# A recurrent cell over 64 steps: weight differences moved from GpSimd to VectorE, biases loaded by SP, bias operations merged or moved

## The chip, the cores and the metric

The kernel runs on one core of a Trainium2 chip. The metric is the device time in microseconds (us) of one execution; the median of three runs is given. Engines: PE is TensorE, DVE is VectorE, ACT is ScalarE, POOL is GpSimd, SP is the engine that issues most transfers.

## The reference, cut to what matters

A GRU cell is run over 64 steps on a batch of 128, with 512 channels, in float32, and its states are added to the input.

```
def cell(h, x):
    gi = x @ W_ih + b_ih
    gh = h @ W_hh + b_hh
    i_r, i_z, i_n = jnp.split(gi, 3, axis=-1)
    h_r, h_z, h_n = jnp.split(gh, 3, axis=-1)
    r = jax.nn.sigmoid(i_r + h_r)
    z = jax.nn.sigmoid(i_z + h_z)
    n = jnp.tanh(i_n + r * h_n)
    h_new = (1.0 - z) * n + z * h
    return (h_new, h_new)
```

x is (128, 64, 512), both weights are (512, 1536), both biases (1536,).

## The kernel before, in words

**Split products.** Each float32 operand of a product is held as a high part, rounded to float32r by ScalarE (`copy`, line 411), and a low part, which is the operand less its high part. A product is then three matmuls: high by high, high by low, low by high (`products`). VectorE forms the low parts of the weights (`low_piece`, line 639) and of the transposed state (`split_state`, line 657); GpSimd those of the inputs and of their sums (line 540).

**Two steps at a time.** The reset and update gates' input products of two steps are formed together from seven half products, a scheme with sums and differences of the weight blocks. The blocks R11 and R21 are the reset gate's two halves of rows, R12 and R22 the update gate's. Four differences are made once: T1 = R12-R11, T2 = R22-T1, T3 = R22-R12, T4 = R21-T2. On the input side GpSimd forms s12 and s34 per pair of steps (lines 554 to 564), and ScalarE rounds them. The products go into the PSUM banks ps_a, ps_b, ps_c, ps_d, ps_f; ps_in and ps_hn take the new gate's two sums. VectorE joins partial sums in `combine_b` (lines 680 and 682) and `combine_d` (line 687), partly over the buffer `fifth`.

**The start.** SP issues the transfers of the weights as pieces: PR (four of 128x512), PZ0, PZ1 (the update gate), PN0, PN1 (the new gate), PH (six of the state's weights, in the order reset, new, update), and between them x of step 1 and the transposed first state. The last two PH pieces land in the buffers of PN0 and PN1, so that SP waits for their low parts. ScalarE issues x of step 0 and four small transfers of the biases, loads its table, and rounds the pieces in turn. GpSimd blanks two small tiles, fills a selector `pick` (lines 593 to 605), forms the two first low parts of x and then the four differences T1, T3, T2, T4 (line 548). VectorE follows ScalarE piece by piece. PE runs 14 warm-up matmuls on a blank tile (line 348), the products of step 0's reset gate, seven small matmuls that spread the biases over seven banks (`spread_bias`, line 303), then the input products of the steps 0 and 1. ScalarE keeps four of these banks as bias tiles, and GpSimd subtracts one from another (line 622). Steps 0 and 1 form their input products plainly; the scheme with the differences begins with T1 and T2 for the steps 2 and 3, while step 1 waits for its state.

**A step.** PE: state products of reset, new and update gate (`state_step`), after which come input products of later steps. ScalarE: sigmoid of reset (471 or 506), the copy of s12 to its high part (in the first step of a pair, ahead of Tanh), Tanh (476 or 508), sigmoid of update (478 or 514), biases into ps_in and ps_hn, 7 of 16 block moves of the transposed state, its high part. VectorE: `r * h_n` (693), plus ps_in (696), three operations to the new state (703, 706, 708), block transposes and 9 moves (643, 651), the low part, the output sum (716). Each engine's order is written out by hand; nothing reorders it. After two unrolled pairs a loop of 4 steps a turn runs, on every engine.

Of the kernel before, what the change touches and what calls it, by code (L numbers as in the profile page):

```python
# [5 lines left out]
P = 128  # L6
# [3 lines left out]
WARM_UP = 14  # L10
# [4 lines left out]
R11, R21, R22, T1, T2, T3, T4 = range(7)  # L15
# [3 lines left out]
ROWS, LOW_ROWS = 6, 32  # L19


def build(nc, x_t, x_last, cond, cond_t, w_ih, w_hh, b_ih, b_hh, out_t):
# [16 lines left out]
    with ExitStack() as ctx:  # L39
# [6 lines left out]
        def sem(name):  # L46
# [42 lines left out]
        fifth = raw[:, 0, 0, :]  # L89
# [27 lines left out]
                   for n, at in ((T1, RAW11), (T2, RAW22), (T3, RAW12), (T4, RAW21))]  # L117
# [84 lines left out]
        def _(sp):  # L202
            def load_x(t, u):
                sp.dma_start(x_raw[u][:, :], x_t[bass.ds(t, 1), :, :].rearrange("a p n -> p (a n)")
                             ).then_inc(x_loaded[u], 16)
# [5 lines left out]
            def load_piece(n):  # L211
                to, source, _, _ = pieces[n]
                if n in loaded_over:
                    sp.wait_ge(w_lo_ready[loaded_over[n]], 1)
                sp.dma_start(to, rows(source)).then_inc(w_loaded[n], 16)

            for n in PR:
                load_piece(n)
            load_x(1, 1)
# [33 lines left out]
        def _(pe):  # L253
            def add_product(out, a, w, first=False, last=False):
                return nc.tensor.matmul(out[:, :], a, w, start=first, stop=last, skip_group_check=True)  # L255
# [18 lines left out]
            def new_gate_inputs(a_hi, a_lo, t, first=False):  # L274
                if not first:
                    pe.wait_ge(seed_in_ready, t)
                for k, cs in enumerate((k0, k1)):
                    if first:
                        pe.wait_ge(w_lo_ready[(PN0, PN1)[k]], 1)
                    done = half_product(ps_in, a_hi, a_lo, k, wn_hi[:, cs, :], wn_lo[:, cs, :], last=k == 1)  # L280
                done.then_inc(in_sum_ready, 1)
# [24 lines left out]
            def plain_products(out, a_hi, a_lo, factors, first=False):  # L306

                for k, (factor, waits) in enumerate(factors):
                    for n in waits:
                        pe.wait_ge(w_lo_ready[n], 1)  # L310
                    half_product(out, a_hi, a_lo, k, wr_hi[:, factor, :, :], wr_lo[:, factor, :, :], last=k == 1)
# [38 lines left out]
            chunk = [slice(c * P, (c + 1) * P) for c in range(C)]  # L350
            pe.wait_ge(x0_hi_ready, 1)
            for c in range(C):
                factor = (R11, R21)[c // HC]
                pe.wait_ge(w_hi_ready, PR[c] + 1)
                add_product(ps_c, x0_hi[:, chunk[c]], wr_hi[:, factor, c % HC, :], first=c == 0)
                pe.wait_ge(w_lo_ready[PR[c]], 1)
                add_product(ps_c, x0_hi[:, chunk[c]], wr_lo[:, factor, c % HC, :])
            pe.wait_ge(x0_lo_ready, 1)
            for c in range(C):
                add_product(ps_c, x0_lo[:, chunk[c]], wr_hi[:, (R11, R21)[c // HC], c % HC, :])  # L360

            pe.wait_ge(pick_ready, 6)
            pe.wait_ge(bias_hi_ready, 2)
# [5 lines left out]
            pe.wait_ge(x1_lo_ready, 1)  # L369
            plain_products(ps_a[0], x1_hi, x1_lo, ((R11, ()), (R21, ())))  # L370
            plain_products(ps_b, x0_hi, x0_lo, ((R12, (PZ0,)), (R22, (PZ1,))))
            pe.wait_ge(bias_kept, 4)
            new_gate_inputs(x0_hi, x0_lo, 0, first=True)
# [26 lines left out]
        def _(act):  # L400
            act.dma_start(x_raw[0][:, :], x_t[0, :, :]).then_inc(x_loaded[0], 16)
            for base in (0, LOW_ROWS):
                for m, b in enumerate((b_ih, b_hh)):
                    act.dma_start(scratch[base + m:base + ROWS:2, 0, :], b.rearrange("(g n) -> g n", g=G)  # L404
                                  ).then_inc(bias_loaded, 16)

# [35 lines left out]
            act.wait_ge(rows_blank, 1)  # L442
            for base in (0, LOW_ROWS):
                copy(bias_row[base:base + ROWS, :], bias_raw[base:base + ROWS, :]).then_inc(bias_hi_ready, 1)
# [5 lines left out]
            for n, bank_ in ((BIAS_IN, ps_in), (BIAS_HN, ps_hn), (BIAS_R, ps_a[1]), (BIAS_ZR, ps_d)):  # L450
                copy(bias[:, n, :], bank_[:, :]).then_inc(bias_kept, 1)
# [3 lines left out]
            round_state()  # L455
            for n in (*PH, PT1, PT2):
                round_piece(n)
# [77 lines left out]
        def _(pool):  # L535
# [6 lines left out]
            def low_piece(n):  # L542
                what, _, hi, lo = pieces[n]
                pool.wait_ge(w_hi_ready, n + 1)
                low_part(lo, what, hi).then_inc(w_lo_ready[n], 1)

            def difference(n, a, b):
                tt(pieces[n][0], a, b, sub).then_inc(t_raw_ready[n], 1)

# [32 lines left out]
            def of_pair(p, turn, k, first=False):  # L582
                low_x0(p, k)
                sums_12(p, turn, k)
                sums_34(p, k)
                low_s12(p)
                low_s34(p)
                if first:
                    low_piece(PT3)
                    low_piece(PT4)  # L590
                low_x1(p, k)

            nc.gpsimd.memset(bias_row.bitcast(f32), 0.0).then_inc(rows_blank, 1)
# [15 lines left out]
            for n in (PR[0], PR[1], PZ0):  # L609
                pool.wait_ge(w_lo_ready[n], 1)  # L610
            difference(PT1, raw[:, RAW12, :, :], raw[:, RAW11, :, :])
            pool.wait_ge(t_raw_ready[PT1], 1)
            pool.wait_ge(w_lo_ready[PZ1], 1)
            difference(PT3, raw[:, RAW22, :, :], raw[:, RAW12, :, :])
            pool.wait_ge(t_raw_ready[PT3], 1)
            difference(PT2, raw[:, RAW22, :, :], raw[:, RAW11, :, :])
            for n in (PR[2], PR[3]):
                pool.wait_ge(w_lo_ready[n], 1)
            pool.wait_ge(t_raw_ready[PT2], 1)
            difference(PT4, raw[:, RAW21, :, :], raw[:, RAW22, :, :])  # L620
# [4 lines left out]
            of_pair(1, 0, 1, first=True)  # L625
# [6 lines left out]
        def _(dve):  # L632
# [3 lines left out]
            def low_piece(n):  # L636
                what, _, hi, lo = pieces[n]
                dve.wait_ge(w_hi_ready, n + 1)
                tt(lo, what, hi.bitcast(f32), sub).then_inc(w_lo_ready[n], 1)  # L639

# [24 lines left out]
            dve.wait_ge(bias_hi_ready, 2)  # L665
            tt(bias_row[low, :], bias_raw[low, :], bias_row[low, :].bitcast(f32), sub).then_inc(bias_lo_ready, 1)
            for n in (PZ0, PZ1, PN0, PN1):
                low_piece(n)
            split_state(1)
            for n in PH:  # L670
                low_piece(n)
            dve.wait_ge(t_raw_ready[PT4], 1)
# [63 lines left out]
            def pair(base, p, k, first=False, early=False):  # L736

                if not first:
                    combine_d(p, k)
                step(base, 2 * k, first_ring=early)  # L740
                if first:
                    dve.wait_ge(bias_zr_ready, 1)
                combine_b(p + 1, 1 - k)
                step(base, 2 * k + 1, first_ring=early)
# [41 lines left out]
```

## Time and profile before

| | |
|---|---|
| median of three runs | 1064.63 us (1062.94 to 1064.79) |
| the profiled execution's own time | 1062.66 us |
| its span | 1060.6 us |
| PE busy | 1044.4 us, 98% |
| VectorE, ScalarE, GpSimd busy | 565.5, 488.0, 285.6 us |
| mean granted clock of PE | 0.997 |

The span runs from the first to the last instruction; some 2 us of the execution lie around it. In rows of the timeline the columns are start and duration in us, engine, line, operation, what is written and read, shape and count, then in brackets the idle time before and what ended it. A merged row gives the time from the first start to the last end. "ACTq" and "SPq" are the issuing of a transfer, not the transfer. A clock of 1.00 is 2.4 GHz, 0.50 is 1.2 GHz.

### The profile page before, as it was taken

The numbers are of one execution on the slowest core, as the hardware profiler recorded it, in microseconds if no ns is written. First come the engines' busy times: TensorE is split into PE (matmuls) and PEld (weight loads), VectorE is DVE, ScalarE is ACT, GpSimd is POOL, SyncE is SP. The second block draws the span as 40 slices with busy tenths as digits, with TensorE's granted clock in tenths as the row PEclk, the third lists the DMA queues.
The fourth block names the chain that finished last, engine by engine and source line by source line (L and its number), as shares of the span: only waits on it lengthen the run. The fifth ranks groups of instructions, "written<-read, shape, count | busy, mean of one in ns | idle before, by whom it ended". The sixth has DMA issues, their size and how long they took to land.

```text
span 1060.6 us, 13187 instructions
## 1 busy us (share of the span) xinstructions
PE 1044.4 (98%) x4443; PEld 835.7 (79%) x4443; DVE 565.5 (53%) x1257; ACT 488.0 (46%) x1101; POOL 285.6 (27%) x277
## 2 busy tenths in 40 slices
PE   7899999999999999999999999999999999999997
PEld 4688888888888888888888888888888888888885
DVE  5854544554645545545545445546455455455454
ACT  6443544544444534445435445444445344454342
POOL 7443123222133231233221232221332312332210
PEclk9999999999999999999999999999999999999999
DMA  7111101011011011011010010110110110110100
GB/s 264 42 33 40 30 31 40 26 33 40 20 40 40 20 40 40 20 40 40 20 40 29 30 40 26 34 40 20 40 40 20 40 40 20 40 40 20 40 30 21
DMA packets 22341, 40.83 MB, mean 38 GB/s; under 512 B 2348, under 2 KB 2604, under 8 KB 22328
## 3 DMA queue, kind: packets, MB, share of 16 engines
q1 hardware_dynamic: 22160, 40.38, 11.7%
q10 hardware_dynamic: 168, 0.29, 0.1%
q8 instruction: 7, 0.11, 0.0%
q14 instruction: 6, 0.05, 0.0%
HBM read 23.88 MB, written 16.78 MB: 38 GB/s over the span
## 4 chain that ended last, share of the span: by engine, by line
PE 96%; DVE 2%; ACT 1%; ACTq 0%; issue 0%; DVEq 0%
PE ps_a L255 25%; PE ps_hn L255 17%; PE ps_in L255 16%; PE ps_c L255 13%; PE ps_b L255 13%; PE ps_d L255 9%; PE ps_f L255 4%; DVE wn_lo L639 1%; DVE hT_lo L657 0%; ACT hT L411 0%; ACTq L404 0%; ACT bias L411 0%; DVE wr_lo L639 0%; ACT L408 0%; DVE wh_lo L639 0%
## 5 line engine op out<-in xcount | busy, mean ns | idle before, releaser
L540 POOL TENSOR_TENSOR x_lo<-x_raw,x_hi 128x512 fp32r<-128x512 f32 x64 | 83.7, 1307 | 458.6 <-ACT x_hi L411 453.7
L693 DVE TENSOR_TENSOR scratch<-scratch,ps_hn 128x512 f32<-128x512 f32 x64 | 43.9, 686 | 292.4 <-PE ps_hn L255 292.4
L411 ACT ACTIVATE hT<-hT_blocks 32x128 f32<-32x128 f32 x441 | 135.4, 307 | 58.0 <-DVE hT_blocks L643 53.6
L540 POOL TENSOR_TENSOR s_lo<-s_raw,s_hi 128x512 fp32r<-128x512 f32 x62 | 91.1, 1469 | 227.0 <-ACT s_hi L411 227.0
L651 DVE COPY hT<-hT_blocks 32x128 f32<-32x128 f32 x567 | 123.5, 218 | 8.9
L255 PE MATMUL ps_in<-wn_hi,x_hi 128*128 128x512 f32 x256 | 101.6, 397 | 1.7 <-DVE wn_lo L639 1.6
L255 PE MATMUL ps_hn<-wh_lo,hT_hi 128*128 128x512 f32 x256 | 101.3, 396 | 0.0
L255 PE MATMUL ps_in<-wn_hi,x_lo 128*128 128x512 f32 x256 | 101.2, 395 | 0.0
L255 PE MATMUL ps_hn<-wh_hi,hT_lo 128*128 128x512 f32 x256 | 101.2, 395 | 0.0
L255 PE MATMUL ps_hn<-wh_hi,hT_hi 128*128 128x512 f32 x256 | 101.2, 395 | 0.0
L255 PE MATMUL ps_in<-wn_lo,x_hi 128*128 128x512 f32 x256 | 101.2, 395 | 0.0
L506 ACT ACTIVATE scratch<-ps_a 128x512 f32<-128x512 f32 x32 | 19.2, 601 | 130.3 <-PE ps_a L255 130.3
L657 DVE TENSOR_TENSOR hT_lo<-hT,hT_hi 128x256 fp32r<-128x256 f32 x128 | 52.0, 446 | 46.9 <-ACT hT_hi L411 46.9
L508 ACT ACTIVATE scratch<-scratch 128x512 f32<-128x512 f32 x32 | 20.3, 634 | 118.7 <-DVE scratch L696 118.7
L703 DVE TENSOR_TENSOR scratch<-h,scratch 128x512 f32<-128x512 f32 x63 | 44.0, 698 | 44.1 <-ACT scratch L476 22.4
L706 DVE TENSOR_TENSOR scratch<-scratch 128x512 f32<-128x512 f32 x63 | 43.6, 692 | 39.3 <-ACT scratch L514 19.6
L411 ACT ACTIVATE s_hi<-s_raw 128x512 fp32r<-128x512 f32 x62 | 38.8, 625 | 53.9 <-POOL s_raw L557 53.9
L255 PEld LDWEIGHTS ps_in<-wn_hi,x_hi 128*128 128x128 f32 x256 | 48.1, 188 | 14.4 <-DVE wn_lo L639 2.1
L255 PEld LDWEIGHTS ps_hn<-wh_lo,hT_hi 128*128 128x128 f32 x256 | 48.1, 188 | 11.6
L255 PEld LDWEIGHTS ps_hn<-wh_hi,hT_hi 128*128 128x128 f32 x256 | 48.1, 188 | 11.6
L255 PEld LDWEIGHTS ps_in<-wn_hi,x_lo 128*128 128x128 f32 x256 | 48.1, 188 | 11.6
L255 PEld LDWEIGHTS ps_hn<-wh_hi,hT_lo 128*128 128x128 f32 x256 | 48.1, 188 | 11.6
(139 smaller groups left out, 2429.6 us busy)
## 6 DMA issues: line engine op xcount, KB each, us to landing
x_raw<-x_t SPq DMA_DIRECT2D x63, 256.0 KB, 2.7
out_t<-out_both SPq DMA_DIRECT2D x63, 256.0 KB, 2.0
raw<-w_ih SPq DMA_DIRECT2D x4, 512.0 KB, 6.9
raw<-w_ih SPq DMA_DIRECT2D x4, 256.0 KB, 4.4
scratch<-w_hh SPq DMA_DIRECT2D x2, 512.0 KB, 9.1
raw<-w_hh SPq DMA_DIRECT2D x2, 512.0 KB, 3.6
out_both<-w_hh SPq DMA_DIRECT2D x1, 512.0 KB, 10.2
s_raw<-w_hh SPq DMA_DIRECT2D x1, 512.0 KB, 10.5
```

The lines of the kernel that those rows point to most:

```text
L255: return nc.tensor.matmul(out[:, :], a, w, start=first, stop=last, skip_group_check=True)
L411: return nc.scalar.activation(to, what, ACT.Copy)
L506: nc.scalar.activation(r_gate, ps_a[k][:, :], ACT.Sigmoid).then_inc(r_ready, 1)
L508: nc.scalar.activation(n_gate, n_gate, ACT.Tanh).then_inc(n_ready, 1)
L540: return tt(to, what, hi.bitcast(f32), sub)
L639: tt(lo, what, hi.bitcast(f32), sub).then_inc(w_lo_ready[n], 1)
L651: last = nc.vector.tensor_copy(to, what)
L657: tt(hT_lo[:, halves[k]], hT[:, halves[k]], hT_hi[:, halves[k]].bitcast(f32), sub).then_inc(hT_lo_ready[k], 1)
L693: tt(r_ghn, r_gate, ps_hn[:, :], mult).then_inc(r_ghn_ready, 1)
L703: tt(h_less_n, h[prev][:, :], n_gate, sub).then_inc(h_less_n_ready, 1)
L706: tt(h_less_n, z_gate, h_less_n, mult).then_inc(z_part_ready, 1)
```

## The change

- The four differences are formed by VectorE: T1 (line 548's work) behind the low part of PN1, T2 behind the low parts of PH, T3 and T4 in the first pair between step 0 and `combine_b`. The low parts of T3 and T4, on GpSimd before, are formed by VectorE behind `combine_b`. GpSimd forms no difference and no low part of a weight.
- Which buffer is overwritten by which difference is exchanged: T1 now takes R12's raw buffer, T3 takes R11's, and `fifth` lies in R12's.
- SP issues the four bias transfers, behind the four PR pieces and ahead of x of step 1, once GpSimd has blanked their buffer. ScalarE issues x of step 0 alone.
- The biases' high part is one copy of 38 rows where it was two of 6. GpSimd blanks the raw tile where it blanked the rounded one.
- ScalarE keeps only the first bias tile ahead of PN0; the other three follow behind the state's high part. PE waits for one tile before the new gate's products and for all four before the first state step.
- The reset products of step 1 are issued with the waits in between that step 0's have, high parts first.
- 13 warm-up matmuls instead of 14.

```
-WARM_UP = 14
+WARM_UP = 13
-        fifth = raw[:, 0, 0, :]
+        fifth = raw[:, 1, 0, :]
-                   for n, at in ((T1, RAW11), (T2, RAW22), (T3, RAW12), (T4, RAW21))]
+                   for n, at in ((T1, RAW12), (T2, RAW22), (T3, RAW11), (T4, RAW21))]
# SP
             for n in PR:
                 load_piece(n)
+            sp.wait_ge(rows_blank, 1)
+            for base in (0, LOW_ROWS):
+                for m, b in enumerate((b_ih, b_hh)):
+                    sp.dma_start(scratch[base + m:base + ROWS:2, 0, :], b.rearrange("(g n) -> g n", g=G)
+                                 ).then_inc(bias_loaded, 16)
             load_x(1, 1)
# PE: first_reset_products is step 0's old code with its operands as arguments
-            pe.wait_ge(bias_hi_ready, 2)
+            pe.wait_ge(bias_hi_ready, 1)
...
-            pe.wait_ge(x1_lo_ready, 1)
-            plain_products(ps_a[0], x1_hi, x1_lo, ((R11, ()), (R21, ())))
+            first_reset_products(ps_a[0], x1_hi, x1_lo, x1_hi_ready, x1_lo_ready, False)
             plain_products(ps_b, x0_hi, x0_lo, ((R12, (PZ0,)), (R22, (PZ1,))))
+            pe.wait_ge(bias_kept, 1)
+            new_gate_inputs(x0_hi, x0_lo, 0, first=True)
             pe.wait_ge(bias_kept, 4)
-            new_gate_inputs(x0_hi, x0_lo, 0, first=True)
             state_step(0, ps_c, ps_b, True)
# ACT
             act.dma_start(x_raw[0][:, :], x_t[0, :, :]).then_inc(x_loaded[0], 16)
-            for base in (0, LOW_ROWS):
-                for m, b in enumerate((b_ih, b_hh)):
-                    act.dma_start(scratch[base + m:base + ROWS:2, 0, :], b.rearrange("(g n) -> g n", g=G)
-                                  ).then_inc(bias_loaded, 16)
...
-            act.wait_ge(rows_blank, 1)
-            for base in (0, LOW_ROWS):
-                copy(bias_row[base:base + ROWS, :], bias_raw[base:base + ROWS, :]).then_inc(bias_hi_ready, 1)
+            copy(bias_row, bias_raw).then_inc(bias_hi_ready, 1)
...
-            for n, bank_ in ((BIAS_IN, ps_in), (BIAS_HN, ps_hn), (BIAS_R, ps_a[1]), (BIAS_ZR, ps_d)):
-                copy(bias[:, n, :], bank_[:, :]).then_inc(bias_kept, 1)
+            copy(bias[:, BIAS_IN, :], ps_in[:, :]).then_inc(bias_kept, 1)
             round_piece(PN0)
             round_piece(PN1)
             act.wait_ge(cond_t_loaded, 16)
             round_state()
+            for n, bank_ in ((BIAS_HN, ps_hn), (BIAS_R, ps_a[1]), (BIAS_ZR, ps_d)):
+                copy(bias[:, n, :], bank_[:, :]).then_inc(bias_kept, 1)
# POOL
-                if first:
-                    low_piece(PT3)
-                    low_piece(PT4)
...
-            nc.gpsimd.memset(bias_row.bitcast(f32), 0.0).then_inc(rows_blank, 1)
+            nc.gpsimd.memset(bias_raw, 0.0).then_inc(rows_blank, 1)
...
-            difference(PT1, raw[:, RAW12, :, :], raw[:, RAW11, :, :])
...
-            difference(PT3, raw[:, RAW22, :, :], raw[:, RAW12, :, :])
...
-            difference(PT2, raw[:, RAW22, :, :], raw[:, RAW11, :, :])
...
-            difference(PT4, raw[:, RAW21, :, :], raw[:, RAW22, :, :])
             pool.wait_ge(bias_kept, 4)
# DVE
+            def difference(n, a, b):
+                tt(pieces[n][0], a, b, sub).then_inc(t_raw_ready[n], 1)
...
             for n in (PZ0, PZ1, PN0, PN1):
                 low_piece(n)
+            dve.wait_ge(w_lo_ready[PZ0], 1)
+            difference(PT1, raw[:, RAW12, :, :], raw[:, RAW11, :, :])
             split_state(1)
             for n in PH:
                 low_piece(n)
-            dve.wait_ge(t_raw_ready[PT4], 1)
+            dve.wait_ge(w_lo_ready[PZ1], 1)
+            dve.wait_ge(t_raw_ready[PT1], 1)
+            difference(PT2, raw[:, RAW22, :, :], raw[:, RAW12, :, :])
             low_piece(PT1)
             low_piece(PT2)
...
                 step(base, 2 * k, first_ring=early)
                 if first:
+                    dve.wait_ge(t_raw_ready[PT2], 1)
+                    for c in range(C):
+                        dve.wait_ge(w_lo_ready[PR[c]], 1)
+                    difference(PT3, raw[:, RAW22, :, :], raw[:, RAW11, :, :])
+                    difference(PT4, raw[:, RAW21, :, :], raw[:, RAW22, :, :])
+                    dve.wait_ge(w_lo_ready[PT1], 1)
                     dve.wait_ge(bias_zr_ready, 1)
                 combine_b(p + 1, 1 - k)
+                if first:
+                    low_piece(PT3)
+                    low_piece(PT4)
                 step(base, 2 * k + 1, first_ring=early)
```

## Rows read from the trace of the kernel before

**Rows 1.** The page: span, busy time and instructions of each engine.
```profile
span 1060.6 us, 13187 instructions
PE 1044.4 (98%) x4443; PEld 835.7 (79%) x4443; DVE 565.5 (53%) x1257; ACT 488.0 (46%) x1101; POOL 285.6 (27%) x277
```

**Rows 2.** Windows: PE, PEld, DVE, ACT, POOL busy, granted clock, DMA share, GB/s.
```profile
10.00:12.00 2.00, 2.00 (x7) 1.52 (x6) 1.18 (x3) 1.98 (x4) 1.00 (x1) 0.50 1.05 406
...
100.00:1000.00 900.00, 900.00 (x3859) 725.15 (x3858) 474.16 (x1091) 413.46 (x950) 232.27 (x224) 1.00 0.10 33
```

**Rows 3.** Waits of PE, whole span: total us, times, longest.
```profile
PE ps_c L255 <- DVE wh_lo L639: 3.5, 1, 3.5
```

**Rows 4.** Chain that ended last, 0 to 62 us: start, duration, what.
```profile
14.87 2.07 ACT bias L411 x4
...
17.90 5.75 DVE wn_lo L639 x2
...
28.86 4.58 PE ps_c L255 x12
33.44 2.79 PE ps_hn L255 x12
...
41.87 3.07 PE ps_in L255 x12
...
50.73 3.07 PE ps_a L255 x12
```

**Rows 5.** Timeline of VectorE, 20 to 40 us.
```profile
20.24 3.42 DVE L639 TENSOR_TENSOR wn_lo<-raw,wn_hi 128x1024 fp32r<-128x1024 f32 x1
23.58 4.00 DVE L657 TENSOR_TENSOR hT_lo<-hT,hT_hi 128x256 fp32r<-128x256 f32 x2
27.50 2.35 DVE L639 TENSOR_TENSOR wh_lo<-scratch,wh_hi 128x1024 fp32r<-128x1024 f32 x2
...
33.18 2.32 DVE L639 TENSOR_TENSOR wh_lo<-raw,wh_hi 128x1024 fp32r<-128x1024 f32 x1
35.42 3.44 DVE L639 TENSOR_TENSOR wr_lo<-raw,wr_hi 128x1024 fp32r<-128x1024 f32 x2
38.78 0.68 DVE L693 TENSOR_TENSOR scratch<-scratch,ps_hn 128x512 f32<-128x512 f32 x1
```

**Rows 6.** Timeline of GpSimd, 13 to 28 us.
```profile
13.53 9.04 POOL L548 TENSOR_TENSOR raw<-raw 128x1024 f32<-128x1024 f32 x3 [1.25 <-DVE wr_lo L639]
22.74 3.16 POOL L548 TENSOR_TENSOR raw<-raw 128x1024 f32<-128x1024 f32 x1 [0.17 <-POOL raw L548]
25.86 1.44 POOL L622 TENSOR_TENSOR bias<-bias 128x512 f32<-128x512 f32 x1
```

**Rows 7.** Timeline of VectorE, steps 1 and 2 and the steps behind.
```profile
56.71 0.69 DVE L693 TENSOR_TENSOR scratch<-scratch,ps_hn 128x512 f32<-128x512 f32 x1 [3.76 <-PE ps_hn L255]
...
65.10 0.76 DVE L657 TENSOR_TENSOR hT_lo<-hT,hT_hi 128x256 fp32r<-128x256 f32 x2 [0.69 <-ACT hT_hi L411]
...
72.11 0.69 DVE L693 TENSOR_TENSOR scratch<-scratch,ps_hn 128x512 f32<-128x512 f32 x1 [5.04 <-PE ps_hn L255]
```

**Rows 8.** Timeline of ScalarE, 4 to 41 us.
```profile
4.59 1.28 ACT L408 ACT_TABLE_LOAD   x1 [4.59 <-issue]
...
8.98 1.28 ACT L411 ACTIVATE wh_hi<-scratch 6x512 fp32r<-6x512 f32 x2 [0.29 <-DMA scratch<-b_hh]
...
40.21 0.63 ACT L476 ACTIVATE scratch<-scratch 128x512 f32<-128x512 f32 x1 [1.77 <-DVE scratch L696]
```

**Rows 9.** Timelines of the issuing queues: SP's weight pieces, ScalarE's biases.
```profile
0.76 1.96 SPq L215 DMA_DIRECT2D raw<-w_ih  x4
...
1.21 1.27 ACTq L404 DMA_DIRECT2D scratch<-b_ih  x1
...
3.89 0.67 ACTq L404 DMA_DIRECT2D scratch<-b_hh  x1
```

**Rows 10.** The page's DMA issues: count, KB each, median us to landing.
```profile
x_raw<-x_t SPq DMA_DIRECT2D x63, 256.0 KB, 2.7
```

More of the change, by code:

```diff
@@ L348, in _, with first_reset_products @@
                 nc.tensor.matmul(ps_f[:, :], blank[:, 0:P], blank, start=True, stop=True)
[L350 to L360, printed above, removed]
+            def first_reset_products(out, a_hi, a_lo, hi_ready, lo_ready, first):
+                chunk = [slice(c * P, (c + 1) * P) for c in range(C)]
+                pe.wait_ge(hi_ready, 1)
+                for c in range(C):
+                    factor = (R11, R21)[c // HC]
+                    pe.wait_ge(w_hi_ready, PR[c] + 1)
+                    add_product(out, a_hi[:, chunk[c]], wr_hi[:, factor, c % HC, :], first=first and c == 0)
+                    pe.wait_ge(w_lo_ready[PR[c]], 1)
+                    add_product(out, a_hi[:, chunk[c]], wr_lo[:, factor, c % HC, :])
+                pe.wait_ge(lo_ready, 1)
+                for c in range(C):
+                    add_product(out, a_lo[:, chunk[c]], wr_hi[:, (R11, R21)[c // HC], c % HC, :], last=c == C - 1)
+            first_reset_products(ps_c, x0_hi, x0_lo, x0_hi_ready, x0_lo_ready, True)
             pe.wait_ge(pick_ready, 6)
-            pe.wait_ge(bias_hi_ready, 2)
+            pe.wait_ge(bias_hi_ready, 1)
             pe.wait_ge(bias_lo_ready, 1)
@@ L540, in low_part @@
                 return tt(to, what, hi.bitcast(f32), sub)
[L542 to L548, printed above, removed]
             def sums_12(p, turn, k):
@@ L580, in low_x1, with of_pair @@
                 low_part(x1_lo[:, :], x_raw[2 * k + 1][:, :], x1_hi[:, :]).then_inc(x1_lo_ready, 1)
-            def of_pair(p, turn, k, first=False):
+            def of_pair(p, turn, k):
                 low_x0(p, k)
@@ L608, in _ @@
             low_x1(0, 0)
-            for n in (PR[0], PR[1], PZ0):
-                pool.wait_ge(w_lo_ready[n], 1)
-            difference(PT1, raw[:, RAW12, :, :], raw[:, RAW11, :, :])
-            pool.wait_ge(t_raw_ready[PT1], 1)
-            pool.wait_ge(w_lo_ready[PZ1], 1)
-            difference(PT3, raw[:, RAW22, :, :], raw[:, RAW12, :, :])
-            pool.wait_ge(t_raw_ready[PT3], 1)
-            difference(PT2, raw[:, RAW22, :, :], raw[:, RAW11, :, :])
-            for n in (PR[2], PR[3]):
-                pool.wait_ge(w_lo_ready[n], 1)
-            pool.wait_ge(t_raw_ready[PT2], 1)
-            difference(PT4, raw[:, RAW21, :, :], raw[:, RAW22, :, :])
             pool.wait_ge(bias_kept, 4)
@@ L624, in _ @@
             pool.wait_ge(w_lo_ready[PH[3]], 1)
-            of_pair(1, 0, 1, first=True)
+            of_pair(1, 0, 1)
             with pool.Fori(1, TURNS) as turn:
@@ L664, in _ @@
             low = slice(LOW_ROWS, LOW_ROWS + ROWS)
-            dve.wait_ge(bias_hi_ready, 2)
+            dve.wait_ge(bias_hi_ready, 1)
             tt(bias_row[low, :], bias_raw[low, :], bias_row[low, :].bitcast(f32), sub).then_inc(bias_lo_ready, 1)
@@ L741, in pair @@
                 if first:
+                    dve.wait_ge(t_raw_ready[PT2], 1)
+                    for c in range(C):
+                        dve.wait_ge(w_lo_ready[PR[c]], 1)
+                    difference(PT3, raw[:, RAW22, :, :], raw[:, RAW11, :, :])
+                    difference(PT4, raw[:, RAW21, :, :], raw[:, RAW22, :, :])
+                    dve.wait_ge(w_lo_ready[PT1], 1)
                     dve.wait_ge(bias_zr_ready, 1)
                 combine_b(p + 1, 1 - k)
+                if first:
+                    low_piece(PT3)
+                    low_piece(PT4)
                 step(base, 2 * k + 1, first_ring=early)
```

## The prediction, made before the changed kernel was run

> **What bounds the kernel now.** I began with the page: PE is busy 1044.4 of 1060.6 us [rows 1], so 16.2 us are left that it does not fill. The windows put them outside the middle: PE is full from 100 to 1000 us [rows 2]. Its longest wait of all is one of 3.5 us for a low part of the state's weights [rows 3], which is needed once, at the start. The chain that ended last, read from its start, shows what runs there: after the bias copies it goes over two low parts on VectorE (5.75 us) to the first state product at 28.86 us, and then mostly over PE into the second state step at 50.73 us [rows 4]. From there on PE is bound by its own products. So a change can pay only by moving that 50.73 us forward, and all that it moves reaches the end.
>
> Why is VectorE slow there? Its subtractions of 128x1024 take 2.35 us for two, so 1.21 us apiece with an overlap of 0.07 [rows 5], but the one at 20.24 us takes 3.42 us, and two of 128x256 take 4.00 us. GpSimd's four differences run in that stretch, 12.2 us in all [rows 6]. The starts and ends interlock: when GpSimd's third ends at 22.57 us, VectorE's operation of 20.24 us ends 1.1 us later, at 23.66 us; GpSimd's fourth was issued at 22.74 us and ends at 25.90 us, 2.3 us after that. So operations with both inputs in SBUF take turns, each waiting for the whole of the other's. The operation at 38.78 us reads PSUM and takes 0.68 us beside a GpSimd operation: no turn. Alone, GpSimd's 128x1024 takes 2.3 us.
>
> **The change, part by part.** *Differences.* VectorE loses the turns: 5.75+4.00 us become 2.27+0.76 (two of 128x256 where GpSimd is quiet [rows 7]), and three later ones, 2.32 us and two in 3.44 us [rows 5], lose 1.1+1.2 us; together 9.0 us. It gains two differences in that stretch. No row has a difference on VectorE; the nearest row is its own subtraction of this size at 1.14 us spacing (2.35 us for two), and I take that; the ends are 1.04 us (twice the growth from 0.69 us at 512 to 1.21 at 1024) and 1.4 us (twice 128x512 at 0.69 us). GpSimd keeps one bias subtraction, 1.44 us with its turn [rows 6], which I let hold VectorE once by 1.1 us; the ends are 0 and 1.44 us. Net on VectorE: 9.0-2.3-1.1 = 5.6 us.
>
> *Biases.* Four DMA issues leave ScalarE, where they held the table load until 4.59 us [rows 8], and come behind the first four weight pieces on SP. Issued on ScalarE the first took 1.27 us and the last, like the two between, 0.67 [rows 9]. I take 0.67 each on SP, 2.7 us (ends 2.6 and 5.1); the wait for GpSimd's memset in front is for its first piece of work, done before SP has issued the fourth weight piece, and costs nothing. Behind them are x1, four weight pieces, the state, four more pieces. The 16 DMA engines are full at 406 GB/s [rows 2], so most of the 2.7 us is backlog. x0 and the first pieces, 1.31 million bytes, are through at about 5.8 us; x1, issued at 5.4 us, moves bytes perhaps 1.4 us later, an estimate: of the 2.7 us that a transfer of 256 KB takes to land in the quiet stretch [rows 10] the bytes are 0.65 us at the full rate, and I halve the rest and add a little. The engines run dry for about 1.0 us (ends 0 and 2.7), and the last pieces land that much later. A page speaks against this move: the Trainium skill, DMA: Bandwidth & Descriptors, section Issuing engines are not separate DMA queues, says that issuing from several engines saves the sequencer's time of starting a transfer and nothing else. By that rule this change gives away 2.7 us of issuing on SP and no bandwidth; the rows agree that the issue time is real and that the engines are already full. The biases were last issued at 3.89 us and held ScalarE until 8.98 us [rows 8, 9], 5.1 us; on an emptier queue 2.7 us is the nearest other landing [rows 10]. That makes 7.5 to 9.9 us; ScalarE is free for them at 7.7 us, and I take 7.8.
>
> *ScalarE.* Table load at 1.2 us, so x0 is rounded when it lands (5.0, was 6.0), the four first pieces by 7.7 (8.7). The bias is one copy, not two (0.65 us saved of 1.28 [rows 8]). The three later bias copies, 1.5 us of the 2.07 [rows 4], go behind the new-gate pieces and the state.
>
> *PE.* One warm-up matmul less, hidden. The first products still wait for VectorE's first low part, about 7.5 us. The clock granted in 10 to 12 us was 0.50 [rows 2], 1.2 GHz, after a stretch with idle time; I expect that again, so 11 products at 0.43 us end near 12.2 and the seven bias products near 13.9 us. With no stall left, 36 products of 0.233 us (2.79 us for 12 [rows 4]) bring the first state product to 22.3 us instead of 28.86.
>
> *Then the order on each engine.* ScalarE: bias from the bank 13.9, new-gate pieces by 16.3, state by 16.9, three biases by 18.4, six state pieces of 0.95 us by 24.1 (the last is loaded by about 23). VectorE: new-gate lows from 15.4 to 17.8, difference one to 18.9, the turn of the bias subtraction to 20.1, state to 20.9, six lows to 27.7, difference two to 28.8, two more lows to 31.1. The reset sum's multiply, at 38.78 us before [rows 5], thus starts at 31.1: 7.7 us earlier. PE finishes the 36 state products at 30.7 and twelve input products at 33.5 us.
>
> *What is late next.* The Tanh of step 0 stands behind ScalarE's copy of s12 in `first_step`, and that waits for GpSimd. Its x0 copy comes after the rounding of the second difference: 30.3 us. GpSimd's low part waits for VectorE's turn until 31.1, takes 1.2, its two sums 0.7 each: 33.7. The copy ends at 34.3, Tanh starts there, 2 us after its own operands, and 5.9 us before its old 40.21 us [rows 8]. From Tanh everything up to 50.73 us has its old lengths, so the second state step starts at 44.8 us (PE stands idle 2.4 us, from 33.5 to 35.9, before the new-gate inputs of [rows 4] at 41.87): **5.9 us gained**.
>
> *Step 1.* VectorE was idle 3.76 us before its multiply at 56.71 us [rows 7]. In that gap now go two differences and two low parts, 4 x 1.14 = 4.6 us, and GpSimd's two operations take turns with the first two, 2.3 us: its multiply comes 3.1 us late. Tanh, z and the new state follow. PE waits 0.65 us for the last low part before the next pair, and 1.1 us for the state: **1.75 us given back**. In later steps VectorE waits 5.04 us for PE [rows 7], so the lateness ends there. On GpSimd the lows left out had stood before x1's low part; nobody waits for them.
>
> Sum: 5.9-1.75 = 4.2 us. The profiled execution took 1062.66 us with its span of 1060.6; it becomes 1058.5. It is 1.97 us under the median of three runs, 1064.63; off that median the forecast is 1060.4 us. Only 0.2%, about 2.1 us, can be told from no change.
>
> **Rivals.** *More gained.* If the copy of s12 does not hold Tanh (2 us) and the turns in step 1 fall into idle time (1.75 us), the gain is 4.2+3.75, near 8 us: 1056.6. For it: before, Tanh waited for VectorE, not for that copy [rows 8]. Against: in step 0 VectorE leaves no idle time. Chance 0.15.
>
> *A filled VectorE takes it back.* From 17.90 to 40 us VectorE never waits longer than 0.1 us (no row of [rows 5] shows idle time), and the change adds six operations, 6.8 us, to it, against 9.0 us of turns. If none of the late four is hidden the net is 2.2 us gained: 1062.4. The Trainium skill, Perfetto Trace Analysis, section Optimizing Scalar/DVE Operations, advises the opposite move, off a saturated VectorE to ScalarE or even GpSimd, with the caveat that the shared SBUF port may spoil it; the trace shows exactly that caveat, a subtraction at 3.42 us for 1.21. Chance 0.15.
>
> *Clock.* The 3.5 us idle before 28.86 us [rows 3] were followed by twelve products in 4.58 instead of 2.79 us [rows 4], a loss of 1.8 us. If the new idle times (near 34, 53 and 60 us) each bring such a loss, with one saved at 28.86, it is 3.6 us more: 0.6 us gained, 1064.0, no change. Chance 0.06.
>
> *Slower.* The place is PE from the first state product to the second state step, 78 products. If idle time spread through the stage held 1.2 GHz for all of it, the loss is 0.2 us for each product. Beyond the nine that ran slow there before it eats the gain of 4.2 us at 21 products and shows as slower from 32; at 50 it is 10 us lost: 1070. Against it: twelve products brought the clock back before [rows 4]. Chance 0.04.
>
> That the change does not do what it says is no case: the differences are plainly issued on VectorE.
>
> **Numbers.** Forecast 0.60, with its own spread of 2 to 6.5 us gained. Range 1055.8 to 1064.2: the lower end is the case of more gained, with the lower price of a difference (0.1 us on each of six to eight operations); the upper takes in the filled VectorE and the clock. Faster by over 0.2% is 0.60, 0.15 and half of 0.15: 0.83; within 0.2% the other half and the clock case, 0.13; slower 0.04.
>
> **What would show it.** VectorE's new-gate low parts at 1.2 us each; the first state product near 22 us with no PE gap of over 1 us before it; GpSimd's sums after 31 us and the s12 copy right ahead of Tanh near 34 us; the second state step near 44.8 us; VectorE's multiply of step 1 some 3 us behind PE, and a short PE wait near 53 us. Wrong: low parts still near 3 us; the last state piece landing after 25 us; PE at 1.2 GHz beyond the first products.

## The result, and the profile after

The changed kernel takes 1059.04 us in the median of 6 runs (1058.05 to 1060.13), the kernel before 1063.79 us in 6 runs taken with them (1062.58 to 1064.89). The ratio is 0.9955, with an interval of 0.9942 to 0.9968: 4.75 us faster. The forecast was 4.2 us and 1060.4 us; of the 1.4 us between the two times 0.8 lie in the starting point, 1064.63 us in three runs and 1063.79 in six. The profiled execution took 1058.05 us with a span of 1055.8 us, 4.8 us less than [rows 1].

VectorE's timeline of the changed kernel, where [rows 5] stood before:

```profile
9.62 1.67 DVE L648 TENSOR_TENSOR wh_hi<-scratch,wh_hi 6x512 fp32r<-6x512 f32 x1
...
14.89 2.36 DVE L618 TENSOR_TENSOR wn_lo<-raw,wn_hi 128x1024 fp32r<-128x1024 f32 x2 [0.80 <-ACT wn_hi L414]
17.16 1.22 DVE L621 TENSOR_TENSOR raw<-raw 128x1024 f32<-128x1024 f32 x1
18.30 1.85 DVE L639 TENSOR_TENSOR hT_lo<-hT,hT_hi 128x256 fp32r<-128x256 f32 x2
20.08 2.35 DVE L618 TENSOR_TENSOR wh_lo<-scratch,wh_hi 128x1024 fp32r<-128x1024 f32 x2
...
30.37 0.68 DVE L679 TENSOR_TENSOR scratch<-scratch,ps_hn 128x512 f32<-128x512 f32 x1
31.09 0.69 DVE L682 TENSOR_TENSOR scratch<-scratch,ps_in 128x512 f32<-128x512 f32 x1
...
44.98 4.56 DVE L621 TENSOR_TENSOR raw<-raw 128x1024 f32<-128x1024 f32 x2
...
53.05 0.68 DVE L679 TENSOR_TENSOR scratch<-scratch,ps_hn 128x512 f32<-128x512 f32 x1
```

The two new-gate low parts take 2.36 us where they took 5.75. The state's split takes 1.85 instead of 4.00 us; the 1.09 us that are left over 0.76 are the one turn of the bias subtraction. A difference costs 1.22 us, as a low part does. The multiply of step 0 starts at 30.37 us (38.78 before). In step 1 the two differences take 4.56 us, two turns among them, and the multiply has no idle time ahead of it any more, where [rows 7] had 3.76 us.

GpSimd's timeline (the bias subtraction, the two sums of step 0, the two low parts of step 1), then ScalarE's:

```profile
17.96 1.58 POOL L601 TENSOR_TENSOR bias<-bias 128x512 f32<-128x512 f32 x1 [7.22 <-ACT bias L414]
...
31.57 0.74 POOL L548 TENSOR_TENSOR s_raw<-x_raw 128x256 f32<-128x256 f32 x1
32.39 0.73 POOL L551 TENSOR_TENSOR s_raw<-s_raw,x_raw 128x256 f32<-128x256 f32 x1
...
44.57 1.65 POOL L542 TENSOR_TENSOR s_lo<-s_raw,s_hi 128x512 fp32r<-128x512 f32 x1 [8.39 <-ACT s_hi L414]
46.18 2.28 POOL L542 TENSOR_TENSOR x_lo<-x_raw,x_hi 128x512 fp32r<-128x512 f32 x1
```

```profile
13.31 0.60 ACT L414 ACTIVATE bias<-ps_in 128x512 f32<-128x512 f32 x1 [0.48 <-PE ps_c L308]
...
29.10 0.61 ACT L414 ACTIVATE x_hi<-x_raw 128x512 fp32r<-128x512 f32 x1
...
33.16 0.63 ACT L414 ACTIVATE s_hi<-s_raw 128x512 fp32r<-128x512 f32 x1 [2.96 <-POOL s_raw L551]
33.69 0.61 ACT L478 ACTIVATE scratch<-scratch 128x512 f32<-128x512 f32 x1
```

The copy of s12 waits 2.96 us for GpSimd's second sum, and Tanh starts right behind it, at 33.69 us. VectorE had its operands at 31.78. Before, the wait ahead of Tanh was on VectorE [rows 8].

PE's timeline, with all its waits from 21 to 64 us:

```profile
21.70 0.40 PE L260 MATMUL ps_c<-wh_hi,hT_hi 128*128 128x512 f32 x1
...
35.33 0.49 PE L260 MATMUL ps_in<-wn_hi,x_hi 128*128 128x512 f32 x1 [2.27 <-ACT ps_in L414]
...
40.67 0.47 PE L260 MATMUL ps_a<-wr_hi,s_hi 128*128 128x512 f32 x1 [0.87 <-ACT ps_c L414]
...
44.18 0.50 PE L260 MATMUL ps_a<-wh_hi,hT_hi 128*128 128x512 f32 x1 [0.48 <-DVE hT_lo L639]
...
53.23 0.47 PE L260 MATMUL ps_b<-wr_hi,s_hi 128*128 128x512 f32 x1 [0.39 <-issue]
...
61.31 0.50 PE L260 MATMUL ps_c<-wh_hi,hT_hi 128*128 128x512 f32 x1 [0.84 <-DVE hT_lo L639]
```

The first state product starts at 21.70 us without a wait (28.86 in [rows 4]), the second state step at 44.18 (50.73): 6.55 us earlier. The third starts 17.13 us behind the second. Before it was 15.51 us (66.24 less 50.73 us), so 1.62 us are given back. 6.55-1.62 = 4.93 us; the rest of the span differs by 0.1 us. (The wait of 0.87 us at 40.67 us was there before, at 47.22 us, with the same length.)

The SP queue of the changed kernel:

```profile
2.61 0.85 SPq L222 DMA_DIRECT2D scratch<-b_ih  x1
3.52 0.66 SPq L222 DMA_DIRECT2D scratch<-b_hh  x1
```

With two more like the second, x1 is issued at 5.61 us. The DMA engines were 43% busy between 6 and 7 us and full again behind that, and ScalarE's waits for the last two state pieces are 0.25 and 0.30 us.

### The profile page after: what moved, and what is told of

Read it like the earlier page. It is cut to its first block, busy times and chain, and to the rows that moved or that the text cites. A ratio compares the mean times of both kernels' runs of the same rounds, so it can differ in the third digit from the quotient of the medians.

```text
span 1055.8 us, 13183 instructions
## 1 busy us (share of the span) xinstructions
PE 1042.0 (99%) x4442; PEld 832.8 (79%) x4442; DVE 568.5 (54%) x1263; ACT 487.6 (46%) x1100; POOL 268.3 (25%) x271
## 4 chain that ended last, share of the span: by engine, by line
PE 94%; DVE 3%; ACT 2%; issue 1%; DMA 0%; POOL 0%; DVEq 0%; ACTq 0%; POOLq 0%
PE ps_a L260 24%; PE ps_hn L260 16%; PE ps_in L260 16%; PE ps_c L260 12%; PE ps_b L260 12%; PE ps_d L260 8%; PE ps_f L260 4%; DVE raw L621 1%; DVE wh_lo L618 1%; ACT hT L414 1%; DVE wr_lo L618 0%; DMA x_raw<-x_t 0%; DVE hT_lo L639 0%; DVE wn_lo L618 0%; DVE wh_hi L648 0%
## 5 line engine op out<-in xcount | busy, mean ns | idle before, releaser
L639 DVE TENSOR_TENSOR hT_lo<-hT,hT_hi 128x256 fp32r<-128x256 f32 x128 | 49.7, 430 | 46.9 <-ACT hT_hi L414 46.9
```

The costliest lines, as they stand in the source:

```text
L639: tt(hT_lo[:, halves[k]], hT[:, halves[k]], hT_hi[:, halves[k]].bitcast(f32), sub).then_inc(hT_lo_ready[k], 1)
```

## The experiments

**Undo one part, or do one part alone.** In `e1_pool_diffs` the six operations went back to GpSimd, in the changed kernel's buffers:

```
+            difference(PT1, ...)   # gpsimd, likewise PT2, PT3, PT4
+                if first:
+                    low_piece(PT3)
+                    low_piece(PT4)
```

> The changed kernel with its four differences and the two low parts of T3 and T4 back on GpSimd; all else (biases by SP, one bias copy, bias tiles later, 13 warm-up matmuls) as changed. Theory A (the time went because VectorE no longer takes turns with GpSimd's differences): VectorE's low parts are again 2.3 to 3.4 us, and the second state step, at 44.18 us in the changed kernel, starts at 48.5 to 50.5; the span is 1059 to 1061 us. Theory B (the time went through the biases: an earlier start, shorter ScalarE): the second state step stays before 46 us and the span at or below 1057.5 us.

Span 1061.6 us, second state step at 50.22 us, Tanh at 39.28. VectorE's rows:

```profile
16.02 4.56 DVE L640 TENSOR_TENSOR wn_lo<-raw,wn_hi 128x1024 fp32r<-128x1024 f32 x2
20.51 5.09 DVE L661 TENSOR_TENSOR hT_lo<-hT,hT_hi 128x256 fp32r<-128x256 f32 x2
```

The slow low parts are back, with all the time. The span is 0.6 us above the expected upper end; PE was granted 1.2 GHz in two spells here, one from 26 to 33 us and one from 1047 to 1050 us, of which the second costs 1.5 us (more of such spells below). Theory B falls.

`e2_only_diffs` is the other corner: the kernel before with the differences moved, with the exchange of buffers that they need, and nothing else.

> The kernel before with only the differences moved to VectorE (and the exchange of buffers that they need); biases, their copies, the order of PE and 14 warm-up matmuls as before. Theory A: VectorE starts its new-gate low parts about 3 us later than the changed kernel (17.9 for 14.89 us) but takes no turns; the second state step starts near 47 us and the span is 1058.3 to 1059.5 us, so the differences alone bring about 2 of the 4.8 us and need the biases' part for the rest. Rival A2 (the turns are all of it): span 1056 to 1057. Theory B: span 1060 to 1061, as before.

Span 1059.9 us, Tanh at 34.72 us. The new-gate low parts started at 16.76 us, not 17.9, and took 2.62 us. This execution had two spells of 1.5 us, at 37 to 41 us and at 1045 to 1048 us; less these the span is 1056.9 us, which is rival A2's range and not theory A's. Tanh tells the parts from each other, since it stands ahead of both spells ("biases" stands for all of the change but the differences):

| Tanh of step 0 starts at | biases as before | biases as changed |
|---|---|---|
| differences on GpSimd | 40.21 | 39.28 |
| differences on VectorE | 34.72 | 33.69 |

The differences bring 5.5 or 5.6 us at Tanh, the biases' part 0.9 or 1.0 us, and the two add. So the biases' part is a third of what this expectation gave it. The kernel before was alone among the four in having PE's first products at 1.2 GHz (its bias copy at 14.87 us, 13.72 in e2); as the corners add all the same, that seems to have cost it nothing at Tanh. One part of the change pays less than it seems: the new-gate low parts start 1.87 us earlier in the changed kernel than in e2, but the multiply of step 0 only 1.04 us (30.37 for 31.41). With the later bias copies GpSimd's subtraction falls beside the state's split and takes a turn there (1.85 us, 0.75 in e2).

`e3_bias_on_act` put only the four transfers back on ScalarE.

```
+            act.wait_ge(rows_blank, 1)
+            ... act.dma_start(scratch..., b...)
-            ... sp.dma_start(scratch..., b...)
```

> The changed kernel with the four bias transfers issued by ScalarE again, ahead of its table load; all else as changed. Theory A: x0 is rounded at 6.0 instead of 5.18 us, the bias copy starts near 9.0 instead of 7.79 us, weights land about 1 us earlier but are not waited for; the new-gate low parts start near 15.5 instead of 14.89 us and the span is 0.3 to 1.0 us longer than 1055.8. Rival C (2.7 us more of issuing on SP are what holds the early weights back): the span is 0.5 to 1.5 us shorter than 1055.8.

x0 is rounded at 6.09 us, the new-gate low parts start at 15.83 and Tanh at 34.63 us: 0.94 us later. The span was 1059.8 us, 4.0 more, of which two spells of PE (38 to 41 and 1045 to 1048 us) are 3.0, so 1.0 us is left. The issue of transfers on SP costs less than it frees on ScalarE; rival C falls. The one bias copy, the later bias tiles, PE's new order and the warm-up matmul less were not undone one by one.

**Is it the turns?** `e7_pool_reads` and `e8_pool_writes` put extra work on GpSimd's idle stretch behind 19.6 us; its result is not used.

```
+            for n in range(4):     # e8: 9 memsets of s12_lo
+                tt(s12_lo[:, :], x_raw[0][:, :], x_raw[1][:, :], add).then_inc(extra_done, 1)
+                pool.wait_ge(extra_done, n + 1)
```

> The changed kernel with four more additions of 128x512 on GpSimd, reading two tiles in SBUF, behind its bias subtraction at 19.6 us, where it was idle until 29.86 us; their result is not used. Theory A (two-input operations in SBUF take turns): each costs VectorE about 1.1 us, VectorE's multiply of step 0 moves from 30.37 to about 34.8 us, and the span grows by 3.5 to 4.7 us less what the wait of Tanh hides (1.9 us), so to 1057.5 to 1060 us. Rival F (VectorE was slow before for another reason, such as the DMA traffic or the banks it read): nothing moves, span within 0.5 us of 1055.8.

> As the run before, but nine fills of 128x512 on GpSimd (about 0.5 us each, 4.7 us together) that read nothing. Theory A, with turns only where GpSimd reads: VectorE's low parts keep 1.21 us and the span is within 0.3 us of 1055.8. Rival G (any GpSimd operation takes a turn): VectorE's multiply of step 0 moves by about 4 us and the span by 2 to 4 us.

With reading operations, VectorE and then GpSimd:

```profile
18.26 2.97 DVE L643 TENSOR_TENSOR hT_lo<-hT,hT_hi 128x256 fp32r<-128x256 f32 x2
21.16 4.52 DVE L622 TENSOR_TENSOR wh_lo<-scratch,wh_hi 128x1024 fp32r<-128x1024 f32 x2
25.60 2.29 DVE L622 TENSOR_TENSOR wh_lo<-out_both,wh_hi 128x1024 fp32r<-128x1024 f32 x1
```

```profile
19.46 7.34 POOL L605 TENSOR_TENSOR s_lo<-x_raw 128x512 fp32r<-128x512 f32 x4
```

With fills:

```profile
20.33 2.35 DVE L622 TENSOR_TENSOR wh_lo<-scratch,wh_hi 128x1024 fp32r<-128x1024 f32 x2
22.60 1.21 DVE L622 TENSOR_TENSOR wh_lo<-out_both,wh_hi 128x1024 fp32r<-128x1024 f32 x1
```

```profile
19.73 5.20 POOL L605 MEMSET s_lo<- 128x512 f32 x9
```

Four readers stretched four of VectorE's operations by 1.1 us each (one in the state's split, 2.97 us for 1.85, and three low parts), and Tanh and the span moved by 4.3 us (38.00 us, 1060.1 us). PE had a spell at 1.2 GHz from 25 to 29 us here; PE waited 2.7 us behind it, ahead of the new-gate inputs, so it cost nothing. The fills, 5.2 us of GpSimd time, stretched none, and the span was 1056.1 us, 0.3 us more, as x0 landed 0.2 us later. Rivals F and G fall. The Trainium skill, SBUF — State Buffer, section Who interferes with whom, says the same: a VectorE instruction with two inputs in SBUF contends with a GpSimd instruction that reads SBUF, and not with one that only writes. My subtraction of 1.9 us for Tanh's wait was wrong: the copy of s12, which makes that wait, is itself behind VectorE's second difference and moves with it.

**The two waits named in the forecast.** `e4_tanh_first` moves one copy in ScalarE's order of the first step.

```
-                if more:
+                if more and not first:
                     copy(s12_hi[:, :], s12[:, :]).then_inc(s12_hi_ready, 1)
...
                 seed(ps_in, BIAS_IN, seed_in_ready)
+                if first:
+                    act.wait_ge(s12_ready, p + 1)
+                    copy(s12_hi[:, :], s12[:, :]).then_inc(s12_hi_ready, 1)
```

> The changed kernel with ScalarE's copy of s12 in the first step moved from before Tanh to behind the bias of ps_in. Theory A (Tanh of step 0 is held 1.9 us by that copy, which waits for GpSimd): Tanh starts at 31.8 instead of 33.69 us, PE's new-gate inputs at 33.4 instead of 35.33 us, the second state step at 42.3 us; span 1053.7 to 1054.3 us. Rival D (the path would be held by PE or by the s12 product instead): the second state step gains less than 1 us, span above 1054.8 us.

```profile
31.74 0.63 ACT L478 ACTIVATE scratch<-scratch 128x512 f32<-128x512 f32 x1 [1.61 <-DVE scratch L685]
```

Tanh waits for VectorE again, and the second state step starts at 42.27 us, 1.91 us earlier. The span, 1055.4 us, was above the range expected, and by rival D's bound it would have told for D. The windows of its last stretch (PE busy, clock, DMA share, GB/s) say why not:

```profile
1038.00:1040.00 2.00, 0.30 (x2) 1.00 0.00 0
1040.00:1042.00 2.00, 1.78 (x5) 0.60 0.01 5
1042.00:1044.00 2.00, 2.00 (x7) 0.55 0.37 133
```

Behind PE's wait of 1.92 us ahead of the last state step the granted clock was 0.50, 1.2 GHz, for some 3.4 us. The changed kernel's profiled execution had 1.00 there. From the second state step on, 1013.1 us passed here and 1011.6 us there: the spell cost 1.5 us.

`e5_diffs_in_gap` forms T3 and T4 in VectorE's gap ahead of the state's split.

```
                 transpose_state(t, s, first_ring and u == 0)
+                if first_ring and u == 0:
...
+                    difference(PT3, raw[:, RAW22, :, :], raw[:, RAW11, :, :])
+                    difference(PT4, raw[:, RAW21, :, :], raw[:, RAW22, :, :])
                 split_state(t + 2)
...
                 if first:      # behind the step, ahead of combine_b
-                    difference(PT3, raw[:, RAW22, :, :], raw[:, RAW11, :, :])
-                    difference(PT4, raw[:, RAW21, :, :], raw[:, RAW22, :, :])
```

> The changed kernel with the differences T3 and T4 formed in VectorE's idle 3.40 us ahead of the state's split in step 0 (40.3 to 43.7 us), not behind the output sum. Theory A (1.6 us are given back in step 1 since VectorE's multiply comes 2.9 us late): the multiply of step 1 follows its PE sum within 0.6 us, PE no longer waits for low parts or the third state step's state, and the span is 1.3 to 1.8 us shorter than 1055.8. Rival E (the turns with GpSimd's two low parts, not the differences, make it late): the multiply stays over 1.5 us late and the span is less than 0.8 us shorter.

```profile
40.37 2.36 DVE L621 TENSOR_TENSOR raw<-raw 128x1024 f32<-128x1024 f32 x2
...
51.73 0.69 DVE L679 TENSOR_TENSOR scratch<-scratch,ps_hn 128x512 f32<-128x512 f32 x1 [0.46 <-PE ps_hn L260]
```

The differences take 2.36 instead of 4.56 us, and the multiply waits for PE again, so rival E falls. (The edit takes both the work and the turns out of the gap; it does not part the one from the other.) PE waits neither for low parts nor for the third step's state. The span was 1057.2 us, longer, not shorter. Two spells account for it. One is near 1045 us, 1.5 us as above. For the other, two windows (as above) and PE's chain:

```profile
37.00:38.00 1.00, 1.00 (x4) 0.50 0.00 0
38.00:39.00 1.00, 1.00 (x4) 0.50 0.00 0
```

```profile
35.37 4.60 PE ps_in L260 x12
```

In the changed kernel these twelve products, right behind the wait of 2.27 us, took 3.06 us. 1057.2-1.5-1.5 = 1054.2 us, 1.6 less than 1055.8. That was an inference here; the timed runs below bear it out.

**The clock.** `e9_short_warm_up` has 4 warm-up matmuls instead of 13.

> The changed kernel with 4 warm-up matmuls instead of 13, so that PE is idle from about 3 to 6.4 us and is granted 1.2 GHz in its first products. Theory H (the early clock is on the path through the first bias tile, which ScalarE waits for before the new gate's pieces): the bias copy moves from 13.31 to 14.5 to 15.2 us, and the span is 1.0 to 1.8 us longer than 1055.8. Rival I (hidden in PE's wait of 2.27 us at 33 us): less than 0.3 us longer. If H holds, the two levels among executions of the changed kernel (1058.05 and 1059.7 us) are this clock.

Median of 6 runs 1059.8 us (ratio to before 0.9964, 0.9951 to 0.9978), between 1058.56 and 1061.15. Its profile, the eleven first products in the chain and the window around them (PE busy, clock, DMA share, GB/s):

```profile
7.93 5.06 PE ps_c L260 x11
```

```profile
9.00:12.00 3.00, 3.00 (x9) 1.00 0.96 326
```

The first products start 0.43 us apart, the bias copy at 14.88 us, 1.57 us later, and Tanh at 35.26. So the early clock is on the path (H), through ScalarE's wait for the bias product; but the runs still show two levels (1058.56 to 1058.97 and 1060.62 to 1061.15), so these are not the early clock, against what was expected. By the lower levels, 1058.6 to 1059.0 against 1058.1, it cost less in those executions, 0.5 to 0.9 us; they have no trace, and why is open.

`after_again` repeats the changed kernel, and `e11_filled` keeps PE busy in its two long waits, with products whose results nobody uses:

```
+            def keep_busy(n):
+                for _ in range(n):
+                    add_product(ps_f, x1_hi[:, 0:P], wr_hi[:, R11, 0, :], first=True, last=True)
...
+            keep_busy(8)           # ahead of new_gate_inputs of step 1
...
+                    keep_busy(6)   # ahead of the last state step
```

> The changed kernel once more, unedited, beside the three others of this call. Two levels again, near 1058.1 and 1059.7 us, as one spell of PE at 1.2 GHz or none falls behind its wait of 2.3 us near 33 us or that of 1.9 us near 1040 us; a third level near 1061.2 us if both do.

> The changed kernel with PE kept busy in its two long waits: eight products into the unused bank ps_f ahead of step 1's new-gate inputs (1.9 of 2.27 us) and six ahead of the last state step (1.4 of 1.93 us); their results are not used. Theory J (the levels are spells of 1.2 GHz behind these waits, each 1.5 us): all executions lie within 0.6 us of 1058.1 and the median is 1058.1 to 1058.6 us, 0.5 to 1.5 us under the changed kernel's. Rival K (the levels have another cause, such as the chip or the transfers): two levels remain, 1.5 us apart, and the median does not fall.

The unedited kernel took 1058.14, 1058.40, 1059.45 and 1059.73 us. The filled one took 1057.93 to 1058.38 us in five runs, median 1058.05 (ratio to before 0.9944, 0.993 to 0.9958). The median is 0.88 us under the unedited kernel's 1058.93, and the upper level is gone. The mean granted clock of each execution tells more. Of the ten executions of the changed kernel five took 1058.05 to 1058.44 us at 0.999 or 1.000, and five 1059.45 to 1060.13 us at 0.998; a spell of 3.4 us at half the clock is 0.0016 of the span. So the levels are the clock (theory J), and rival K falls, with none of five filled executions on the upper level against five of ten. One execution does not fit: that of e9 at 1060.62 us has a mean clock of 1.000.

**Better than both.** `e6_both` joins e4 and e5. `e10_all` adds the six products at the end and this on GpSimd:

```
             low_x0(0, 0)
+            pool.wait_ge(bias_lo_ready, 1)
             low_x1(0, 0)
```

> The changed kernel with both edits: the copy of s12 behind the bias of ps_in in the first step, and the differences T3 and T4 in VectorE's idle time ahead of the state's split. Theory A: the two gains add, 1.9 and 1.65 us; without a spell the span is 1052.3 us and the execution 1054.5 us, with the spell at the end 1056.1 us; median 1054.5 to 1056.1 us. PE's wait near 33 us shrinks to under 0.6 us, so no spell follows it. Rival L (VectorE's gap is not long enough once Tanh is earlier): the state's split comes late and the sum is under 2.5 us.

> As the run before, with six products ahead of the last state step and with GpSimd's second low part of x held until VectorE has formed the biases' low part (9.62 to 11.29 us in the changed kernel, 1.0 us of it a turn). Theory: the first bias products start at 10.4 instead of 11.43 us, of which weights that land at 13.05 us let 0.3 to 0.5 us through; with no spell the span is 1051.8 to 1052.1 us, all executions within 0.6 us of 1054.1 us, median 1053.9 to 1054.6 us.

e6_both: median 1054.55 us of 5 runs, four from 1054.49 to 1054.59 and one at 1056.07 (ratio to before 0.9914, 0.9901 to 0.9928); span 1052.3 us, PE's wait ahead of the new-gate inputs 0.4 us. The one at 1056.07 us has a mean clock of 0.998, the others 0.999 or 1.000. The two gains add to 3.5 us; rival L falls. e10_all: median 1054.29 us of 4 runs, 1053.99 to 1054.38 (0.9908, 0.9892 to 0.9923), span 1051.9 us. Its bias low part takes 0.68 us, no turn:

```profile
9.70 0.68 DVE L658 TENSOR_TENSOR wh_hi<-scratch,wh_hi 6x512 fp32r<-6x512 f32 x1
...
30.07 0.68 DVE L689 TENSOR_TENSOR scratch<-scratch,ps_hn 128x512 f32<-128x512 f32 x1
```

That brings 0.35 us at the multiply against e6_both's 30.42. This is the fastest version tried, 4.64 us under the changed kernel's median taken with it (1058.93 us). The spans of two profiled executions without a spell, 1055.9 and 1051.9 us, differ by 4.0 us; the other 0.6 us is the clock.

## Why the prediction was right, step by step

The time lay 1.4 us under the forecast and inside its range, and the main mechanism held. One step was wrong (PE's early clock) and two terms were missing (the turn of the bias low part, the spells behind PE's waits).

- **Turns, 9.0 us.** Right. VectorE's low parts and splits have the durations that were put in; the multiply of step 0 came at 30.37 us for 31.1. Between the start of the new-gate low parts and that multiply the net was forecast at 5.6 us and is 5.4 (20.88 us before, 15.48 now). That it is turns between readers of SBUF was argued from starts and ends, and e7 and e8 show it.
- **A difference on VectorE, 1.14 us.** Right: 1.22 us, 2.36 us for two.
- **Biases.** Issues of 0.85 and 0.66 us for 0.67, the engines half idle for one microsecond, the biases there when ScalarE was free at 7.79 us. Right. What the steps missed is the bias low part on VectorE: it took 1.67 us for 0.68, since GpSimd's low part of x1 took its turn first, and PE waited 0.35 us for it; e10 takes just that away.

```profile
9.01 1.72 POOL L542 TENSOR_TENSOR x_lo<-x_raw,x_hi 128x512 fp32r<-128x512 f32 x1 [1.78 <-ACT x_hi L414]
```

```profile
11.43 0.47 PE L308 MATMUL ps_in<-wh_hi 38*128 38x512 f32 x1 [0.35 <-DVE wh_hi L648]
```
- **PE's early clock.** Wrong. 11 products at 0.43 us were expected; the profiled execution had 1.00 throughout, and the first products started 0.23 to 0.34 us apart. The first state product was at 21.70 instead of 22.3 us. ScalarE's bias copy starts at 13.31 for 13.9 us. At the clock that was forecast, in e9, it starts at 14.88: there the first product that waits for a low part comes at 7.93 for 7.5 us, and eleven take 5.06 for 4.7. So the sum was 1.0 us short at its own clock, and the full clock gave 1.57 us; that the two come out near the forecast is luck.
- **Tanh behind s12.** Right: expected at 34.3 us, 33.69 measured, 1.9 us behind its own operands; e4 takes just that away.
- **Gain up to the second state step, 5.9 us.** 6.55 us measured. By e9 the early clock is 1.57 us of it; without that the gain would have been 5.0 us, 0.9 less than forecast.
- **Given back in step 1, 1.75 us.** 1.62 us measured, by the two waits named (0.55 and 1.0 us); e5 takes it away. So of the edits it is the place of T3 and T4, beside GpSimd's two low parts, that costs. The two gaps are longer than the idle times shown (0.39 and 0.84 us) since the starts of the products are compared, less the 0.233 us of their usual spacing.
- **The clock rival.** It was given 0.06 as a case in which every new wait brings a spell. What the runs show is in between: the wait of 2.27 us near 33 us (2.3 to 2.7 us in the variants) was followed by a spell in the traces of e2, e3, e5 and e9 and not in those of e7, e8 and the changed kernel. The old wait of 1.9 us near 1040 us was followed by one in e1 to e5 and not in e6 to e9 and the changed kernel. Where it was priced, in e2, e4 and e5, one cost 1.5 us. This is a term that the sum lacked, and it makes the two levels under the median difference of 4.75 us.
- **A filled VectorE.** Six operations more were paid for by the turns; only the last four were in part uncovered. Not borne out.

What stays open: how the kernel before divides between its two groups of times (1062.5 to 1063.3 and 1064.5 to 1065.1 us). Its profile, of the lower group, has the spell behind the wait of 3.5 us. The lower group has a mean clock of 0.996 or 0.997 and the upper of 0.995, which one more spell would give; that it is the one near the end was not seen in a trace.

## What to carry to other kernels

An operation that is idle-time work on GpSimd is paid for by VectorE if both read SBUF with two inputs: here VectorE paid 1.1 us for one of 128x512 and 2.2 us for one of 128x1024, against 1.2 us for doing that one itself, and nothing for a fill. When work is moved into an engine's gap, look for who else is active in that very gap; the same two differences cost 4.56 us in one gap and 2.36 in another. And before a gain is read off single profiles, compare the granted clock behind each of PE's waits: two edits worth 1.9 and 1.6 us looked like 0.4 us and like a loss.

## What was not expected of the hardware

PE's waits of 1.9 and 2.3 us were followed by a spell at 1.2 GHz in the traces of some variants and not in those of others with the same waits, and the mean clocks of ten executions of one program split evenly in the same way; a spell cost 1.5 us, and filling the waits with unused products took the spread of the runs from 1.6 to 0.45 us. In e9 the row for 9 to 12 us shows a clock of 1.00 while products start 0.43 us apart, which is the spacing of 1.2 GHz elsewhere: there the spacing of the products was the surer sign.
